# Graph attention over 128 samples: the probabilities of the last six samples transposed on TensorE, and another order of work in the last steps

### Which function is being tuned?

```python
h = jnp.maximum(_layernorm(x, axis=-1), 0.0)
q, k, v = _heads(h @ Wq + bq), _heads(h @ Wk + bk), _heads(h @ Wv + bv)
scores = jnp.einsum('bhqd,bhkd->bhqk', q, k) / np.sqrt(64)
bias = jnp.where(adj, 0.0, -9e15)[:, None]
probs = jax.nn.softmax(scores + bias, axis=-1)
ctx = jnp.einsum('bhqk,bhkd->bhqd', probs, v)
ctx = ctx.transpose(0, 2, 1, 3).reshape(128, 128, 384)
out = x + (ctx @ Wf + bf)
```

### Which lines change?

For samples 122 to 127 `turn_blocks`, `turn_out` and `turn_in` are skipped. Instead TensorE transposes the six heads against the identity into the two `ps_qk` banks (`turn_probs`), three heads each; ScalarE copies one bank to its half of `pT` and VectorE the other, and the context matmuls wait for the two copies. From step 123 on the order is another: on TensorE scores stand ahead of the out projection, on VectorE the masks of s+1 stand ahead of the residual and the block transpose is gone, and on ScalarE the two context evictions stand between the first and the last three heads of the exponentials. The contexts of samples 126 and 127 and the out projections of 125 to 127, before in steps 128 to 130, all stand in step 128.

```diff
@@ -53,6 +53,8 @@
     SPLIT_LO_AT = (START + 5, START + 5, START + 6, START + 7)
     ZERO_AT = START + 7
     END = B + LAG_C
+    TAIL = B - GROUP - 1
+    BY_PE = TAIL - 1
 
     with ExitStack() as ctx:
         def sb(name, shape, dt=F32):
@@ -258,6 +262,22 @@
 
             return it * (2 * HI_STEPS) + (((s + 1) // GROUP + 1) * HI_STEPS + sum(1 + kind for kind, _ in TILE[:t]) + n)
 
+        def in_tail(it, s):
+
+            return isinstance(it, int) and s >= TAIL
+
+        def by_pe(it, s):
+
+            return isinstance(it, int) and BY_PE <= s < B
+
+        def p_half(s, half):
+
+            return pT[:, s % 2, :, half * HALF:(half + 1) * HALF, :].rearrange("p i h n -> p h i n")
+
+        def p_bank(half):
+
+            return ps_qk[half][:, 0:HALF * P].rearrange("p (h i n) -> p h i n", h=HALF, i=Q)
+
         def head_scores(h):
 
             return ps_sc[h // 4][:, h % 4 * P:h % 4 * P + P]
@@ -330,7 +350,7 @@
 
             def turn_out(it, s):
 
-                if not inside(it, s):
+                if not inside(it, s) or by_pe(it, s):
                     return
                 r = s % 2
                 back, made = [held(sp, v) for v in ((lap(it, s, 2) - 1) * 16, count(it, s, plus=1))]
...
@@ -469,14 +489,15 @@
                 act.activation(h_rows[:, s % 2, :], x_in[:, s % X_RING, :], ACT.Relu,
                                bias=shift[:, s % N_RING, :], scale=rstd[:, s % N_RING, :]).then_inc(h_ready, 1)
 
-            def exps(it, s):
-                if not inside(it, s):
-                    return
-                for h in range(NH):
+            def exps(it, s, heads):
+                if not inside(it, s):
+                    return
+                for h in heads:
                     wait(act, masked, count(it, s, NH, h + 1))
                     last = act.activation(probs[:, s % 2, h, :], probs[:, s % 2, h, :], ACT.Exp,
                                           bias=neg_max[:, h:h + 1], scale=-1.0, accum_out=row_sum[:, h:h + 1])
-                last.then_inc(exp_done, 1)
+                if NH - 1 in heads:
+                    last.then_inc(exp_done, 1)
 
             def hT_to_hi(it, s):
                 if not inside(it, s):
@@ -496,6 +517,12 @@
                         act.activation(to, tile_bank(t)[rows, :].rearrange("p (j n) -> p j n", j=GROUP),
                                        ACT.Identity, bias=bias_qk[rows, kind * C + c:kind * C + c + 1]).then_inc(qk_hi_ready, 1)
 
+            def copy_turned(it, s):
+                if not by_pe(it, s):
+                    return
+                act.wait_ge(p_turned, s - BY_PE + 1)
+                act.activation(p_half(s, 0), p_bank(0), ACT.Copy).then_inc(p_copied, 1)
+
             def ctx_to_hi(it, s):
                 if not inside(it, s):
                     return
@@ -505,7 +532,23 @@
                 act.activation(cT_hi[:, r, :, :].rearrange("p c n -> p (c n)"), ps_ctx[r][:, 0:H], ACT.Copy).then_inc(cT_hi_ready, 1)
 
             def step(it, s):
-                exps(it, s)
+                if in_tail(it, s):
+
+                    if s % 2 and s < B:
+                        exps(it, s, range(HALF))
+                        ctx_to_hi(it, s - LAG_C)
+                        ctx_to_hi(it, s - LAG_C + 1)
+                        exps(it, s, range(HALF, NH))
+                        copy_turned(it, s - 1)
+                    elif s < B:
+                        exps(it, s, range(NH))
+                        copy_turned(it, s - 1)
+                    if s == B:
+                        ctx_to_hi(it, B - 2)
+                        copy_turned(it, B - 1)
+                        ctx_to_hi(it, B - 1)
+                    return
+                exps(it, s, range(NH))
                 if s % 2:
                     ctx_to_hi(it, s - LAG_C)
                     ctx_to_hi(it, s - LAG_C + 1)
@@ -561,13 +604,46 @@
                     return
                 wait(pe, v_drained, count(it, s, plus=1))
                 wait(pe, cT_split, count(it, s, plus=-1))
-                wait(pe, pT_loaded[s % 2], lap(it, s, 2) * 16)
+                if by_pe(it, s):
+                    pe.wait_ge(p_copied, 2 * (s - BY_PE + 1))
+                else:
+                    wait(pe, pT_loaded[s % 2], lap(it, s, 2) * 16)
                 for h in range(NH):
                     o = D * (h % 2)
                     last = pe.matmul(ps_ctx[s % 2][o:o + D, (h // 2) * P:(h // 2 + 1) * P],
                                      v_rows[:, s % V_RING, h * D:(h + 1) * D], pT[:, s % 2, :, h, :],
                                      start=True, stop=True)
                 last.then_inc(ctx_ready, 1)
+
+            def turn_probs(s):
+
+                pe.wait_ge(p_copied, 2 * (s - BY_PE))
+                pe.wait_ge(qk_drained, B // GROUP * TILES)
+                pe.wait_ge(probs_ready, s + 1)
+                for h in range(NH):
+                    last = pe.transpose(ps_qk[h // HALF][:, h % HALF * P:(h % HALF + 1) * P], probs[:, s % 2, h, :], ident[:])
+                last.then_inc(p_turned, 1)
+
+            def tail(s):
+
+                if s < B:
+                    if s % 2:
+                        context(0, s - LAG_C)
+                        context(0, s - LAG_C + 1)
+                    if s == TAIL:
+                        turn_probs(s - 1)
+                    project_v(0, s + LEAD_V)
+                    if s > TAIL:
+                        turn_probs(s - 1)
+                    scores(0, s + 1)
+                    project_out(0, s - LAG_C)
+                if s == B:
+                    context(0, B - 2)
+                    project_out(0, B - 3)
+                    turn_probs(B - 1)
+                    project_out(0, B - 2)
+                    context(0, B - 1)
+                    project_out(0, B - 1)
 
             def project_v(it, s):
                 if not inside(it, s):
@@ -608,6 +684,9 @@
                              lambda c: w_hi[:, W_F, c, :], lambda c: w_lo[:, W_F, c, :]).then_inc(proj_ready, 1)
 
             def step(it, s):
+                if in_tail(it, s):
+                    tail(s)
+                    return
                 if isinstance(it, int) and s < 1:
 
                     project_qk(it, s)
@@ -667,10 +746,19 @@
                 if not inside(it, s):
                     return
                 wait(dve, exp_done, count(it, s, plus=1))
+                if by_pe(it, s):
+                    dve.wait_ge(probs_ready, s)
+                    dve.sem_inc(dve_passed)
                 dve.reciprocal(inv_sum[:], row_sum[:]).then_inc(inv_ready, 1)
 
+            def copy_turned(it, s):
+                if not by_pe(it, s):
+                    return
+                dve.wait_ge(p_turned, s - BY_PE + 1)
+                dve.tensor_copy(p_half(s, 1), p_bank(1)).then_inc(p_copied, 1)
+
             def turn_blocks(it, s):
-                if not inside(it, s):
+                if not inside(it, s) or by_pe(it, s):
                     return
                 wait(dve, turned_out[(s + 1) % 2], lap(it, s - 1, 2) * (16 * Q))
                 wait(dve, probs_ready, count(it, s, plus=1))
@@ -713,7 +801,33 @@
                 dve.tensor_tensor(out_rows[:, s % O_RING, :], ps_out[:, 0:H], x_res[:, s % X_RING, :],
                                   ALU.add).then_inc(out_ready, 1)
 
+            def tail(s):
+
+                if s < B:
+                    if s % 2:
+                        split_context(0, s - LAG_C)
+                        split_context(0, s - LAG_C + 1)
+                    drain_v(0, s + LEAD_V)
+                    if s % 2:
+                        invert_sums(0, s)
+                        copy_turned(0, s - 1)
+                    else:
+                        copy_turned(0, s - 1)
+                        invert_sums(0, s)
+                    mask_and_max(0, s + 1)
+                    residual(0, s - LAG_C)
+                if s == B:
+                    split_context(0, B - 2)
+                    residual(0, B - 3)
+                    copy_turned(0, B - 1)
+                    residual(0, B - 2)
+                    split_context(0, B - 1)
+                    residual(0, B - 1)
+
             def step(it, s):
+                if in_tail(it, s):
+                    tail(s)
+                    return
                 if isinstance(it, int) and s + LEAD_M < GROUP:
                     row_moments(it, s + LEAD_M)
                 turn_h_blocks(it, s + LEAD_B)
```

More of the change, by code:

```diff
@@ L161, in bass_preln_graph_attention @@
         turned_out = [sem(f"turned_out{i}") for i in range(2)]
+        p_turned = sem("p_turned")
+        p_copied = sem("p_copied")
         pT_loaded = [sem(f"pT_loaded{i}") for i in range(2)]
```

### What did one profiled run look like?

How to read it: one execution, slowest core, us unless ns; L and a number is a source line. 1 busy time by engine, 2 the same in 40 slices (tenths; PEclk the granted TensorE clock), 3 DMA queues, 4 the chain that set the end, 5 groups by cost and what they waited for, 6 DMA issues and landing times.

```text
span 1121.0 us, 27666 instructions
## 1 busy us (share of the span) xinstructions
PE 1062.1 (95%) x6720; PEld 955.7 (85%) x6720; DVE 865.4 (77%) x2982; ACT 698.3 (62%) x2152; POOL 649.7 (58%) x1351
## 2 busy tenths in 40 slices
PE   0789999999999999999999999999999999999986
PEld 0568899899989989998998999999898999989975
DVE  5667878788787888878788787878878788887663
ACT  4555766666666666666666666666666666676541
POOL 3336566665656666575566656656566665655442
PEclk9899999999999999999999999999999999999998
DMA  7447777777877777787787787778778777867554
GB/s 220 108 116 212 214 214 224 212 230 212 223 215 211 225 211 227 217 220 215 207 222 219 218 230 206 225 207 225 215 219 233 196 231 211 223 206 212 142 160 136
DMA packets 200859, 231.74 MB, mean 207 GB/s; under 512 B 22912, under 2 KB 176256, under 8 KB 200832
## 3 DMA queue, kind: packets, MB, share of 16 engines
q1 hardware_dynamic: 200832, 231.43, 72.7%
HBM read 130.68 MB, written 100.66 MB: 206 GB/s over the span
## 4 chain that ended last, share of the span: by engine, by line
PE 86%; DMA 5%; DVE 3%; POOL 2%; SPq 1%; issue 1%; ACT 1%; DVEq 0%; POOLq 0%; ACTq 0%
PE ps_qk L538 33%; PE ps_v L538 18%; PE ps_out L538 16%; PE ps_sc L555 11%; PE ps_ctx L567 8%; DMA turned<-shared 2%; DMA shared<-turned 2%; POOL shared L439 1%; SPq L341 1%; DMA shared<-in_L_gnn_Wf_dram 1%; DVE shared L677 1%; DMA h_turned<-h_blocks 0%; ACT shared L477 0%; DVE shared L653 0%; POOL hT_lo L430 0%
## 5 line engine op out<-in xcount | busy, mean ns | idle before, releaser
L477 ACT ACTIVATE shared<-shared,neg_max 128x128 f32<-128x128 f32 x768 | 298.2, 390 | 290.0 <-DVE neg_max L653 290.0
L439 POOL TENSOR_SCALAR shared<-shared,inv_sum 128x128 f32<-128x128 f32 x768 | 269.5, 372 | 263.3 <-DVE inv_sum L670 263.3
L538 PE MATMUL ps_qk<-hT_hi,w_hi 128*128 128x512 f32 x576 | 231.2, 401 | 37.1 <-POOL hT_lo L430 35.4
L677 DVE STREAM_TRANSPOSE shared<-shared 128x768 f32<-128x768 f32 x128 | 125.3, 979 | 149.6 <-POOL shared L439 149.5
L538 PE MATMUL ps_qk<-hT_lo,w_hi 128*128 128x512 f32 x576 | 229.0, 398 | 0.0
L538 PE MATMUL ps_qk<-hT_hi,w_lo 128*128 128x512 f32 x576 | 228.0, 396 | 0.0
L653 DVE CUSTOM_DVE_ANT_0 shared<-ps_sc,mask 128x128 f32<-128x128 f32 x768 | 171.6, 286 | 3.5 <-issue 1.4
L496 ACT ACTIVATE k_parts<-ps_qk,bias_qk 64x512 fp32r<-64x512 f32 x192 | 131.2, 683 | 68.1 <-PE ps_qk L538 65.7
L538 PEld LDWEIGHTS ps_qk<-hT_hi,w_hi 128*128 128x128 f32 x576 | 109.2, 190 | 58.8 <-issue 31.1
L555 PE MATMUL ps_sc<-k_parts,q_parts 128*128 128x256 f32 x1152 | 157.3, 281 | 0.7 <-DVE neg_max L653 0.7
L694 DVE SCALAR_TENSOR_TENSOR k_parts<-ps_qk,bias_qk,k_parts 64x512 fp32r<-64x512 f32 x192 | 141.6, 737 | 16.3 <-ACT k_parts L496 14.6
(11 more groups left out here) (39 smaller groups left out, 1713.6 us busy)
## 6 DMA issues: line engine op xcount, KB each, us to landing
turned<-shared SPq DMA_DIRECT2D x512, 96.0 KB, 2.7
shared<-turned SPq DMA_DIRECT2D x128, 384.0 KB, 3.5
x_in<-in_x_dram SPq DMA_DIRECT2D x128, 192.0 KB, 3.5
h_turned<-h_blocks SPq DMA_DIRECT2D x256, 96.0 KB, 2.0
hT_in<-h_turned SPq DMA_DIRECT2D x64, 384.0 KB, 5.1
x_res<-in_x_dram SPq DMA_DIRECT2D x128, 192.0 KB, 3.7
out_dram<-out_rows SPq DMA_DIRECT2D x128, 192.0 KB, 3.5
adj_in<-in_adj_dram SPq DMA_DIRECT2D x32, 64.0 KB, 3.1
```

The costliest lines, as they stand in the source:

```text
L439: last = pool.tensor_scalar(probs[:, s % 2, h, :], probs[:, s % 2, h, :], inv_sum[:, h:h + 1], 1.0, ALU.mult, ALU.mult)
L477: last = act.activation(probs[:, s % 2, h, :], probs[:, s % 2, h, :], ACT.Exp, bias=neg_max[:, h:h + 1], scale=-1.0, accum_out=row_sum[:, ...
L538: last = pe.matmul(o, lhsT, rhs, start=(n == 0), stop=(n == 3 * C - 1))
L677: dve.transpose(blocks.rearrange("p (j h n) -> p h j n", j=Q, h=NH), probs[:, s % 2, :, :].rearrange("p h (j n) -> p h j n", j=Q)).then_in ...
```

### How fast was the old version?

| | us |
|---|---|
| median of three runs | 1124.05 (1123.31 to 1124.96) |
| the profiled execution, time | 1122.84 |
| the profiled execution, span | 1121.0 |
| PE busy in the span | 1062.1 (95%) |
| DVE busy | 865.4 (77%) |
| ACT busy | 698.3 (62%) |
| POOL busy | 649.7 (58%) |
| DMA share of 16 engines, queue q1 | 72.7% |

### What did the forecast say?

The handover of probabilities was taken to set the end. The last projection's end was to move from 1118.1 to 1110.1, the residual and store staying: 1124.05 - 8.0 = 1116.1, stated as 1116.0 us, range 1113.3 to 1119.5.

### Did it help?

The edit saved 1.1% of the run time.

| | before | after |
|---|---|---|
| median, us | 1123.68 (1123.24 to 1124.96, 4 runs) | 1110.91 (1110.54 to 1112.00, 4 runs) |
| profiled span, us | 1121.0 | 1108.8 |
| PE busy in the span, us | 1062.1 | 1060.1 |
| DMA moved, MB | 231.74 | 227.02 |

The ratio is 0.9886 (95% interval 0.9869 to 0.9903): 12.8 us less, where 8.0 had been forecast and 1113.3 was the lower end of the range. The kernel is faster, for more than I had counted.

What follows compares the result with a forecast made beforehand.

Steps and rivals of the forecast that it cites:

- The main cause: At the very end, sample 127's probability handover through DRAM: 9.0 us on the path, replaced by some 1.5 us.
- the term for the stretch in front of that point: Samples 122 to 125 on TensorE: 3.6 us more, about 4.6 us less waits; ends about 1095.4 instead of 1096.4.
- The 4.6 us of waits: TensorE's waits lost in samples 122 to 125, with scores ahead of the out projection and masks ahead of the turn.
- The last stretch: From the end of scores 127 and out 123 to the last projection's end: 14.7 us against 21.7 before.
- The wait for the exponentials and the copy: In the last stretch, TensorE's wait for the exponentials of sample 127 and the copy: 0.8 us.
- The strongest objection: TensorE's clock stays at 0.67 for its last 30 us of work, giving back all 8 us: 1126 us; slower 0.02.

### Why it went 12.8 us and not 8

**The main cause was right, and its size was not.** The end of the kernel before hung on a turn through DRAM: block transpose on VectorE, four writes, one read back, 9.0 us from the normalised probabilities of sample 127 to their first matmul. The change does it with six transposes on TensorE and two copies. That is the main cause of the 12.8 us: with the transposes alone, in the old order of work, the kernel took 9.2 us less (ratio 0.9918, interval 0.9894 to 0.9943), and with only the last two samples turned on TensorE 6.5 us less (0.9942, 0.9922 to 0.9961). So half of the 12.8 us is the two handovers that nothing can cover. The four in front of them add 2.7 us by the ratios, whose intervals overlap, and 1.5 us by the traces.

**The order pays only with them.** The new order alone, all samples by DMA, changed nothing (0.9997), and brought 2.1 us with the block transpose in its old place (0.9981, 0.9968 to 0.9993). The trace with the order alone shows TensorE's waits for the split contexts and residuals falling from 8.1 to 2.0 us and those for landings rising from 4.0 to 9.2. On top of the transposes the order is worth 3.6 us by the ratios, whose intervals touch, and the traces show 3.0 us of waits for split contexts and residuals gone. That the two together bring more than the sum of their single effects is not beyond the noise of the ratios. One trace of each says so: from the first context of the last steps (sample 120, at 1070.50 us before) to the end of the last projection it is 47.5 us before, 39.6 with the transposes alone, 48.9 with the order alone and 36.0 with both. The waits tell why: the order moves TensorE's idle time to the landings, and only the transposes take these away.

**Not all of it lies behind the last sample.** By GpSimd's records sample 127 was normalised at 1103.7 us before, at 1100.2 with the transposes alone and at 1098.3 in the changed kernel. From there to the end of the last projection it took 14.3, 9.4 and 7.5 us. So of the 12.3 us between the two ends, 5.5 had been gained before the last handover began, 0.8 of them before the first step that differs.

**Where the sum failed.** The forecast divided the last steps at the end of the scores of sample 127 and the out projection of 123. Its failed step is the term for the stretch in front of that point: 1.0 us less than before, 3.6 us of added transposes against 4.6 us of waits taken off. It was 3.3 us less. The timeline has the starts of the contexts at both ends of this stretch, before:

```profile
1070.43 1.53 PE L567 MATMUL ps_ctx<-shared 128*64 128x128 f32 x24
...
1096.42 0.88 PE L567 MATMUL ps_ctx<-shared 128*64 128x128 f32 x12
```

and after:

```profile
1069.65 1.53 PE L613 MATMUL ps_ctx<-shared 128*64 128x128 f32 x24
...
1092.32 1.53 PE L613 MATMUL ps_ctx<-shared 128*64 128x128 f32 x24
```

That is 26.0 us against 22.7. I had charged each turn 0.9 us, the price of the twelve records of a context; it took 0.80 once and 0.66 three times, 2.8 us and not 3.6. The 4.6 us of waits went as forecast. What is left, 3.3 - 4.6 + 2.8 = 1.5 us, I had put at nothing: work that was cut up by waits takes longer itself. The four out projections of the stretch stood behind waits before and took 1.8 us each, in the changed kernel 1.56 or 1.57, 1.0 us together. Two contexts that a landing had split took about 1.7 us and take 1.46 in a row. The wait is not the only thing that costs this: a projection straight behind contexts, with no wait, takes 1.76 to 1.78 us in both kernels, and 1.56 behind transposes, scores or another projection. In the chain of the kernel before, one behind contexts and two behind waits:

```profile
1071.96 1.78 PE ps_v L538 x9
...
1088.67 1.80 PE ps_out L538 x9
...
1116.16 1.84 PE ps_out L538 x9
```

In the chain of the changed kernel, one behind scores, two contexts in a row, and one behind them:

```profile
1079.47 1.56 PE ps_out L581 x9
1081.03 1.46 PE ps_ctx L613 x24
1082.49 1.76 PE ps_v L581 x9
```

**The last stretch** I put at 14.7 us against 21.7 before, 7.0 us less. It was 13.3 (1092.39 to 1105.72) against 21.5, 8.2 us less. The wait for the exponentials and the copy was 0.20 us in the trace, not 0.8; two contexts took 1.49 us, not 1.8; the two turns 0.80 and 0.66, not 0.9 each; the first out projection of it started behind transposes and not behind a wait. The forecast's 1118.1 was the start of the last residual; the last projection before ended at 1118.0 (1116.16 and 1.84).

**0.8 us is not seen to be the change's.** The profiled execution of the changed kernel is 0.78 us ahead already before the first step that differs (contexts of the last steps at 1069.72 against 1070.50), and was 0.84 us ahead at 100 us. Other kernels that do the same work up to there reached this point between 1068.55 and 1070.28 us. Together 2.3 + 1.2 + 0.8 = 4.3 us, which with the forecast 8.0 is the 12.3 us between the two ends of the last projection, 1118.00 and 1105.72. The remaining 0.5 of the 12.8 us is the difference between these two executions and the medians.

**The strongest objection** was that TensorE, now the limit with more work, would stay at the low clock and give everything back, 1126 us. Half of it holds: TensorE is the limit. With each transpose done twice, 3.9 us more work, the last steps took 3.2 us longer. The other half is wrong: the granted clock was 0.67 in a stretch of the kernel before in which TensorE stood 3.03 us for a split context, and 1.00, 1.00 and 0.99 in the three stretches of the changed kernel, whose longest wait is 1.33 us. Where landings were kept and the waits grew to 3.4 us and more, matmuls behind them took 0.52 us and not 0.34. What the higher clock is worth in the 12.8 us was not measured by itself; in the kernel before the slow projections of samples 124 and 125 ran beside the turn of 127, off the chain that ended last.

**A narrower theory fell.** I had expected the two last samples alone to bring nearly everything also in the new order. They brought 4.8 us there (0.9957, 0.9939 to 0.9975): the landings of 123 and 125 then stopped TensorE for 3.43 and 3.51 us, against 1.13 and 1.11 in the kernel before.

The trace of the changed kernel has 273 ns for one transpose of 128x128 in float32 and 0.66 us for six in a row. The Trainium skill, in "TensorE: Matmul & The Clock Gate", Part 4: PE-mode transpose, gives about 275 ns for one in bf16 in a kernel's context; for one record, here in float32, the trace agrees. A sum of six such durations would be 1.65 us, an estimate from the page's figure; the chain's 0.66 us shows that they overlap, and it is the figure to add up.

### What carries over to other kernels?

A turn through memory that work covers in the loop lies bare for the last samples; there another way, dearer in TensorE's time (0.66 us a sample here) but short in latency, is worth it. Reordering the work around such a landing brought 0 to 2 us here while the landing stayed, and 3.6 without it: look whether the wait disappears from the list of waits or only changes its name. And when waits of the engine that sets the time go, count more than their idle time: a projection of nine matmuls took 1.8 us behind a wait and 1.56 behind other work, and 2.91 where the clock had fallen.

### What did the runs show of the hardware?

- Six float32 transposes of 128x128 on TensorE take 0.66 us back to back, twelve 1.31: 0.11 us each, while each record lasts 273 ns. Straight behind contexts six take 0.80. The six matmuls of one sample's context, twelve records, take 0.81 to 0.88, those of two samples in a row 1.46.
- A copy of half a sample's transposed probabilities, 128x384 float32 from PSUM, took 0.47 to 0.49 us on ScalarE and 0.52 to 0.56 on VectorE.
- In the kernel before the granted clock was 0.50, the 1.2 GHz level, from 1102.3 to 1109.4 us, behind a wait of TensorE of 3.03 us (0.52 us for a matmul of 128x384 and not 0.34), and 1.00 from 1112.7 us on, behind one of 1.77 us. In the changed order with landings kept, matmuls also ran at that level behind waits of 3.4 to 3.8 us. The length of the last wait does not tell it alone: with the block transpose ahead of the masks, twelve records of a context took 1.41 us behind a wait of 1.78 and 0.88 behind one of 1.77. In the changed kernel, behind 1.33 us, the last projection kept its 1.82 us.
- The kernel before varied by up to 5.7 us between executions on one chip (1121.2 to 1126.9); on the chip of the changed kernel it varied by 1.7 us and the changed one by 1.5. On the former chip its executions of 1125.4 us and more had a mean granted clock of 0.985 to 0.991, the faster ones 0.991 to 0.995. What sets this off I did not find out.
